# Clamped inverse decays of a gated delta-rule attention, moved from VectorE to GpSimd

## The chip, the cores and the metric

The kernel runs on all eight cores of one Trainium2 chip, as one program with one launch; each core makes 128 of the 1,024 output rows. The metric is the time on the device, in microseconds, of the slowest core. Everything is float32. Engines are named as the profile names them: PE (TensorE), DVE (VectorE), ACT (ScalarE), POOL (GpSimd) and SP (SyncE, which issues the DMAs here).

## What is computed

One layer: gated delta-rule attention with a decay per key channel, then a feed-forward part that keeps the largest 102 of 1,024 values of each row, each with a residual sum and a layer norm. The stage that matters here is the projections of the attention (cut; 16 heads of 128 channels, 512 positions for each of two sequences):

```python
q = silu(dwconv_causal(x @ Wq.T, qc_w, qc_b))        # 4 taps along the positions
k = silu(dwconv_causal(x @ Wk.T, kc_w, kc_b)) * SCALE
v = silu(dwconv_causal(x @ Wv.T, vc_w, vc_b))
a = sigmoid(x @ Wa.T + ba)                           # decay, by head and channel
beta = sigmoid(x @ Wb.T + bb)
# for each position t:
err = S @ k_t - v_t
S   = a_t * S - beta_t * err * k_t                   # S: 128 x 128 for each head
o_t = S @ q_t
```

The kernel works with the inverse decay, 1 / a = 1 + exp(-(x Wa + ba)), held below `IA_MAX` = 1e8.

## The kernel before

Each core takes a window of 512 positions that ends with its own 128 (positions ahead of the sequence are zeros). There are three stages in one program: the projections (`project`, about the first 130 us), the recurrence in 16 chunks of 32 positions (`recur`), and norm, gate, output projection and feed-forward part (`finish`).

In the projections channels lie on the 128 partitions and positions along the free dimension. The 16 heads go by in four groups of four (`HG`); `h` is the head, `hg` its group, `hh` its place in the group (0 to 3, "first" to "fourth head" below). Each engine has its own list of work, written out by hand; the lists meet in semaphores alone, and every engine takes its list strictly in order.

PE (`tensor`) makes one unit for each head and each of A, K, V, Q: a matmul of 512 columns (131 for Q) in two halves of the 256 inputs, into one of six banks of PSUM. Within a group the order is K V Q of the first head, K V Q of the second, the four A, then K V Q of the third and of the fourth (`ORDER`). A unit waits until its bank is read out (`freed`). Behind each Q unit PE does a key product of two heads back (`key_products`, L198), which waits for POOL's pair product of that head (`pr`). So the key product of a group's fourth head stands behind Q of the next group's second head, right ahead of that group's four A.

ACT (`scalar`) takes the last tap of each convolution out of PSUM (L248), and, when DVE has added the other three, forms the keys and values with Silu (L264) and the queries (L257). Behind a group's first head it also forms exp(-(x Wa + ba)) of all four heads into `ex` (L283).

DVE (`vector`) adds three taps to each of K, V and Q (L305: six of 512 columns, three of 128 for a head), makes the partner keys two heads back (`partner_keys`, L315), and once for a group a reciprocal (`leaf_decays`, L336). In the second and third head of each group it also makes two clamped inverse decays each (`inverse_decays`, L331): it reads `ex`, adds 1, takes the minimum with `IA_MAX`, and writes `ia`, 512 numbers per partition that stand four floats apart, since the four heads of a group alternate in `ia`.

POOL (`gpsimd`) multiplies neighbouring keys (`pair_products`, L405), one head behind, as soon as ACT's keys are there. In the first head of a group it scales the values of the group before (`values`, L395), in the second it forms that group's running decays (`chunk_decays`, L385 to L390), in the fourth it multiplies the inverse decays by pairs (`products`, L395) and sets aside what the outputs need (`output_decays`, L427 to L429). POOL is idle while it waits for ACT's keys in the second and third head.

The semaphore `ia` counts the clamped inverse decays: `products` waits for four more of them, and ACT's exponentials of the next group wait until the old `ex` has been read.

At the end of the stage POOL's `values` of the last group go to DVE (L1293, L1297), which starts the recurrence.

Of the kernel before, what the change touches and what calls it, by code (L numbers as in the profile page):

```python
# [20 lines left out]
ALU = mybir.AluOpType  # L21
# [10 lines left out]
IA_MAX = 1e8  # L32
LN_EPS = 1e-5

LEAF = 4
# [7 lines left out]
HG = 4  # L43
# [19 lines left out]
def project(nc, ctx, sem, parts, ps, din, scratch, keep, hooks):  # L63


    def sb(name, shape):
        return ctx.enter_context(nc.sbuf_tensor("p1_" + name, shape, F32))
# [11 lines left out]
    ex = [sb(f"ex{i}", [P, S]) for i in range(HG)]  # L79
    pr = [sb(f"pr{i}", [P, S // 2]) for i in two]  # L80
    j3, j4 = sb("j3", [P, STEPS, HG]), sb("j4", [P, STEPS, HG])
    vr, ia, ke = ([], [], [])
# [5 lines left out]
    al, dd, cio, qq, ident = (keep[n] for n in ("al", "dd", "cio", "qq", "ident"))  # L88
# [199 lines left out]
    def vector(dve):  # L288
# [26 lines left out]
            nc.vector.tensor_tensor(ke[par][:, :, 1, 0:LEAF:PAIR, hh], ke[par][:, :, 0, 1:LEAF:PAIR, hh],  # L315
                                         ps[:, KB[h % 2], 0:S // 2].rearrange("p (m t) -> p m t", m=STEPS), ALU.mult).then_inc(sig["ke"], 1)

        def inverse_decays(h):

            hg, j = divmod(h, HG)  # L320
            par = hg % 2
            dve.wait_ge(sig["a_exp"], h + 1)
            if j == 0:
                dve.wait_ge(sig["zeroed"], 4)
                if 48 * (hg // 2 - 1) + 48 > 0:
                    dve.wait_ge(sig["stored"][par], 48 * (hg // 2 - 1) + 48)
                if 3 * (hg - 2) + 3 > 0:
                    dve.wait_ge(sig["vr"], 3 * (hg - 2) + 3)
                if hg - 1 > 0:
                    dve.wait_ge(sig["cio"], hg - 1)  # L330
            nc.vector.tensor_scalar(ia[par][:, :, 0, :, j], ex[h % HG][:, :].rearrange("p (m t) -> p m t", t=LEAF),  # L331
                                         1.0, IA_MAX, ALU.add, ALU.min).then_inc(sig["ia"], 1)

        def leaf_decays(hg, part=slice(0, STEPS)):
            dve.wait_ge(sig["j4"], hg + 1)
            nc.vector.reciprocal(al[:, part, HG * hg:HG * hg + HG], j4[:, part, :]).then_inc(sig["al"], 1)  # L336
# [1 line left out]
        for h in range(H):  # L338
            hg, hh = divmod(h, HG)
            dve.wait_ge(sig["y"], 3 * h + 1)  # L340
            tap(K, h, 2)
            dve.wait_ge(sig["y"], 3 * h + 2)
            tap(V, h, 2)
            dve.wait_ge(sig["tap"], 6 * h + 1)
            tap(K, h, 1)
            dve.wait_ge(sig["tap"], 6 * h + 2)
            tap(V, h, 1)
            dve.wait_ge(sig["tap"], 6 * h + 3)
            tap(K, h, 0)
            dve.wait_ge(sig["tap"], 6 * h + 4)  # L350
            tap(V, h, 0)
            dve.wait_ge(sig["y"], 3 * h + 3)
            tap(Q, h, 2)
            if h >= 2:
                partner_keys(h - 2)
            dve.wait_ge(sig["tap"], 6 * h + 5)
            tap(Q, h, 1)
            if hh in (1, 2):
                inverse_decays(HG * hg + 2 * hh - 2)
            dve.wait_ge(sig["tap"], 6 * h + 6)  # L360
            tap(Q, h, 0)
            if hh in (1, 2):
                inverse_decays(HG * hg + 2 * hh - 1)
            if hh == 0 and hg > 0:
                leaf_decays(hg - 1)
            if h == 2:
                masked_strengths()
# [9 lines left out]
    def chunk_decays(pool, hg, steps=range(LEAVES + 1)):  # L377

        heads = slice(HG * hg, HG * hg + HG)
        A = al[:, :, heads].rearrange("p (c l) h -> p c l h", c=CHUNKS)  # L380
        D = dd[:, :, heads].rearrange("p (c l) h -> p c l h", c=CHUNKS)
        pool.wait_ge(sig["al"], hg + 1 if hg + 1 < GROUPS else GROUPS + 4)
        for l in steps:
            if l == 0:
                nc.gpsimd.tensor_scalar(D[:, :, 0], A[:, :, 0], 1.0, None, ALU.mult).then_inc(sig["d_step"], 1)  # L385
            elif l < LEAVES:
                pool.wait_ge(sig["d_step"], LEAVES * hg + l)
                nc.gpsimd.tensor_tensor(D[:, :, l], D[:, :, l - 1], A[:, :, l], ALU.mult).then_inc(sig["d_step"], 1)
            else:
                nc.gpsimd.tensor_tensor(ac[:, :, heads], D[:, :, LEAVES - 2], A[:, :, LEAVES - 1], ALU.mult).then_inc(sig["ac"], 1)  # L390

    def gpsimd(pool):
# [6 lines left out]
        def pair_products(h):  # L399
            hg, hh = divmod(h, HG)  # L400
            par = hg % 2
            pool.wait_ge(sig["silu"], 3 * h + 1)
            if h - 1 > 0:
                pool.wait_ge(sig["g_mm"], h - 1)
            nc.gpsimd.tensor_tensor(pr[h % 2][:, :].rearrange("p (m t) -> p m t", m=STEPS), ke[par][:, :, 0, 0:LEAF:PAIR, hh],  # L405
                                         ke[par][:, :, 0, 1:LEAF:PAIR, hh], ALU.mult).then_inc(sig["pr"], 1)

        def products(hg):

# [38 lines left out]
        for h in range(H):  # L448
            hg, hh = divmod(h, HG)
            if h >= 1:  # L450
                pair_products(h - 1)
            if h == 3:
                factor_products()
            if hh == 0 and hg > 0:
                values(hg - 1)
            if hh == 1 and hg > 0:
                chunk_decays(pool, hg - 1)
            if hh == 3:
                products(hg)
                if hg + 1 < GROUPS:  # L460
                    output_decays(hg)
# [1488 lines left out]
```

## Time and profile before

| | |
|---|---|
| time, median of 3 runs | 691.81 us (691.47 to 692.9) |
| the profiled execution: its own time | 690.82 us |
| its span, first to last instruction of the slowest core (core 2) | 688.8 us |
| spans of the eight cores | 682.7 to 688.8 us |
| busy: PE, PE's weight loads | 610.4 us (89%), 440.2 us (64%) |
| busy: DVE, POOL, ACT | 507.4 us (74%), 389.1 us (56%), 296.8 us (43%) |
| chain that ended last, by engine | PE 48%, no visible wait 17%, POOL 15%, DVE 13%, ACT 3% |
| clamped inverse decays on DVE (L331) | 16, of 128x512, 24.3 to 122.4 us |

The span runs from the first to the last instruction on a core; the execution's own time has some 2 us around it. Busy shares are means over three stages with different limits, so the stage of the change is read from timelines of its own. In a timeline a row is a start, a duration, an engine, a line and an operation, with output and input; "xN" merges N instructions that follow each other. In brackets stands the idle time of that engine ahead of the row, with what by the profile ended it; where two waits ended near each other the name can be the wrong one. Matmul rows come two to a matmul of float32, and a row of one unit's 512 columns lasts about 0.43 us at the full clock.

### The profile page before, as it was taken

To read this page: it belongs to the slowest core of one execution; us is meant where nothing else is said; L and a number is where in the kernel's file an instruction comes from. 1 tells how busy PE (TensorE), PEld (TensorE's weight loads), DVE (VectorE), ACT (ScalarE), POOL (GpSimd) and SP (SyncE) were. 2 spreads that over 40 slices of the span, in tenths; PEclk is the share of its full clock that TensorE was granted. 3 is DMA by queue.
4 is the path that set the end of the run, shared out by engine and by line. 5 is a ranking of instruction groups with operands and counts; after the bars stand their busy time and mean duration, and the time that the engine had idled before them with its cause. 6 is when DMAs were issued, how large, how long until landed. Compare 5 with 4: busy or idle time off the path is not lost.

```text
span 688.8 us, 16528 instructions; the slowest of 8 cores (682.7 to 688.8 us)
## 1 busy us (share of the span) xinstructions
PE 610.4 (89%) x5982; PEld 440.2 (64%) x5982; DVE 507.4 (74%) x1303; ACT 296.8 (43%) x906; POOL 389.1 (56%) x477
## 2 busy tenths in 40 slices
PE   5979898799989989999999898989998989999954
PEld 2444444567868667687786776757675757678643
DVE  3598999875757867768677787776869687743594
ACT  2886786755735344433434343333333324120101
POOL 8083946743737477685776866845574839440000
PEclk9999999989999999999999999999999999989986
DMA  8149787776175362463634523324040300450000
GB/s 254 44 112 316 206 278 236 202 220 216 37 205 145 124 215 85 147 166 109 217 109 124 177 70 123 115 71 169 2 169 2 143 33 13 140 199 1 0 0 9
DMA packets 50484, 89.64 MB, mean 130 GB/s; under 512 B 3922, under 2 KB 32083, under 8 KB 48100
## 3 DMA queue, kind: packets, MB, share of 16 engines
q1 hardware_dynamic: 50404, 88.58, 40.9%
q8 instruction: 49, 0.80, 0.5%
q14 instruction: 31, 0.25, 0.1%
HBM read 63.40 MB, written 24.84 MB: 128 GB/s over the span
## 4 chain that ended last, share of the span: by engine, by line
PE 48%; issue 17%; POOL 15%; DVE 13%; ACT 3%; DMA 2%; SPq 1%; POOLq 0%; DVEq 0%; ACTq 0%
PE ps L856 16%; DVE p_gp L1233 5%; PE ps L851 4%; PE ps L898 4%; PE ps L218 2%; PE ps L836 2%; POOL p_pr L405 2%; PE ps L862 2%; DVE p_top L1792 2%; DVE p_zw L1798 2%; PE ps L880 2%; PE ps L921 2%; POOL p_vr L395 2%; POOL p_wd L1408 2%; POOL p_pq L1408 2%
## 5 line engine op out<-in xcount | busy, mean ns | idle before, releaser
L1408 POOL TENSOR_TENSOR p_wd<-p_wd,p_rows 128x128 f32<-128x128 f32 (+2 forms) x95 | 107.5, 1132 | 85.1 <-DVE p_wd L1233 82.7
L856 PE MATMUL ps<-p_wd,p_gp 128*128 128x128 f32 x672 | 112.2, 288 | 0.0
L218 PE MATMUL ps<-p_xT,p_w 128*128 128x512 f32 (+1 forms) x256 | 96.4, 531 | 11.5 <-DMA p_w<-wpack 8.0
L1233 DVE TENSOR_TENSOR p_gp<-ps,keep_mn 128x256 f32<-128x256 f32 x224 | 101.7, 490 | 3.6 <-PE ps L851 3.6
L1096 ACT ACTIVATE p_rows<-ps 128x128 f32<-128x128 f32 (+1 forms) x128 | 39.5, 309 | 143.8 <-PE ps L836 143.1
L856 PEld LDWEIGHTS ps<-p_wd,p_gp 128*128 128x128 f32 x672 | 89.3, 192 | 14.7 <-issue 10.3
L305 DVE SCALAR_TENSOR_TENSOR p_y<-ps,p_cw,p_y 128x511 f32<-128x511 f32 (+2 forms) x144 | 79.4, 603 | 14.0 <-ACT p_y L248 13.7
L218 PEld LDWEIGHTS ps<-p_xT,p_w 128*128 128x128 f32 x256 | 46.7, 196 | 62.2 <-issue 54.3
L1237 DVE SCALAR_TENSOR_TENSOR p_u<-ps,keep_sc,p_ru 128x128 f32<-128x128 f32 x128 | 44.6, 349 | 42.8 <-PE ps L856 41.3
L1408 POOL TENSOR_TENSOR p_state<-p_state,p_decay 128x512 f32<-128x512 f32 x56 | 72.1, 1288 | 0.0
L1237 DVE SCALAR_TENSOR_TENSOR p_first<-ps,keep_sc,p_rows 128x128 f32<-128x128 f32 x128 | 45.5, 355 | 30.8 <-PE ps L856 24.0
L856 PE MATMUL ps<-p_first,p_gp 128*128 128x128 f32 x256 | 55.4, 298 | 11.3 <-DVE p_first L1237 9.6
L1408 POOL TENSOR_TENSOR p_ru<-p_rows 128x128 f32<-128x128 f32 x127 | 61.8, 490 | 0.9 <-ACT p_kt L1096 0.9
L1096 ACT ACTIVATE p_cols<-p_ke 128x128 f32<-128x128 f32 x128 | 55.8, 436 | 3.1 <-DMA p_vr<-scratch_vr 3.1
L836 PE MATMUL ps<-keep_ident,p_cols 128*128 128x128 f32 x280 | 53.8, 282 | 3.8 <-DMA p_vr<-scratch_vr 2.0
L856 PE MATMUL ps<-p_u,p_gp 128*128 128x128 f32 x224 | 50.4, 307 | 5.1 <-DVE p_u L1237 5.1
L856 PEld LDWEIGHTS ps<-p_first,p_gp 128*128 128x128 f32 x256 | 39.1, 193 | 21.3 <-issue 19.1
L1454 POOL TENSOR_TENSOR p_pd<-p_pd,p_vr 128x320 f32<-128x320 f32 x15 | 13.0, 865 | 69.0 <-DVE p_pd L1233 69.0
L851 PE MATMUL ps<-p_kk,p_ke 128*32 128x128 f32 (+7 forms) x1024 | 43.4, 241 | 9.1 <-DVE p_gq L1233 4.8
L856 PEld LDWEIGHTS ps<-p_u,p_gp 128*128 128x128 f32 x224 | 35.3, 195 | 18.5 <-DVE p_u L1237 9.8
L405 POOL TENSOR_TENSOR p_pr<-p_ke 128x256 f32<-128x256 f32 x15 | 17.7, 1181 | 50.1 <-ACT p_ke L264 50.1
L1233 DVE TENSOR_TENSOR p_wd<-p_u,p_rows 128x128 f32<-128x128 f32 x111 | 44.5, 401 | 0.0
(201 smaller groups left out, 1243.3 us busy)
## 6 DMA issues: line engine op xcount, KB each, us to landing
p_decay<-scratch_ac SPq DMA_DIRECT2D x14, 1024.0 KB, 5.4
p_w<-wpack SPq DMA_DIRECT2D x16, 512.0 KB, 11.2
p_ia<-scratch_ia SPq DMA_DIRECT2D x14, 512.0 KB, 4.1
p_ke<-scratch_ke SPq DMA_DIRECT2D x14, 512.0 KB, 4.9
p_rows<-scratch_al SPq DMA_DIRECT2D x104, 64.0 KB
scratch_ia<-p_ia SPq DMA_DIRECT2D x2, 2048.0 KB, 9.6
scratch_ke<-p_ke SPq DMA_DIRECT2D x2, 2048.0 KB, 12.0
scratch_ia<-p_ia SPq DMA_DIRECT2D x2, 1792.0 KB, 7.3
```

Source lines behind the costliest of these rows:

```text
L218: mm = nc.tensor.matmul(ps[:, BANK[u], 0:n], w[hg % 2][:, what, k, hh, :], xT[:, k, lo:S], start=(k == 0), stop=(k == KT - 1))
L305: ins = nc.vector.scalar_tensor_tensor(out=out, in0=old, scalar=cw[:, h, at + k:at + k + 1], in1=out, op0=ALU.mult, op1=ALU.add)
L395: mul = lambda o, a, b: nc.gpsimd.tensor_tensor(o, a, b, ALU.mult)
L405: nc.gpsimd.tensor_tensor(pr[h % 2][:, :].rearrange("p (m t) -> p m t", m=STEPS), ke[par][:, :, 0, 0:LEAF:PAIR, hh], ke[par][:, :, 0, 1:LE ...
L836: mm = nc.tensor.transpose(ps[:, CT, i * P:(i + 1) * P], cols[:, m % 2, i, :], ident[:, :])
L851: mm = nc.tensor.matmul(ps[32 * q:32 * q + 32, GB, P * i:P * i + HG * width[s]], leaf_rows(ke[par], q, s), side(q), start=True, stop=True)
L856: return nc.tensor.matmul(out, lhsT, rhs, start=False, stop=True, skip_group_check=True)
L898: mm = nc.tensor.matmul(ps[:, DP[j], P * i:P * i + P], kt[c % 2][rws, HG * half + i, :], ur[rws, HG * half + i, :], start=True, stop=True)
L1096: copy = lambda o, i: nc.scalar.activation(o, i, ACT.Copy)
L1233: mul = lambda o, a, b: nc.vector.tensor_tensor(o, a, b, ALU.mult)
L1237: scaled = lambda o, a, m, b: nc.vector.scalar_tensor_tensor(out=o, in0=a, scalar=sc[:, m:m + 1], in1=b, op0=ALU.mult, op1=ALU.mult)
L1408: mul = lambda o, a, b: nc.gpsimd.tensor_tensor(o, a, b, ALU.mult)
```

## The change

The four clamped inverse decays of a group are formed by POOL instead of DVE: the one of its first head in POOL's turn for the group's second head (behind the running decays), the other three in its turn for the third head (behind the pair product). The operation, its tiles, its semaphore and the waits in front of it are the same. POOL, which multiplies them afterwards, still waits for the semaphore.

```diff
 def vector(dve):
-        def inverse_decays(h):
-            hg, j = divmod(h, HG)
-            par = hg % 2
-            dve.wait_ge(sig["a_exp"], h + 1)
-            if j == 0:
-                dve.wait_ge(sig["zeroed"], 4)
...
-            nc.vector.tensor_scalar(ia[par][:, :, 0, :, j], ex[h % HG][:, :].rearrange("p (m t) -> p m t", t=LEAF),
-                                         1.0, IA_MAX, ALU.add, ALU.min).then_inc(sig["ia"], 1)
...
             tap(Q, h, 1)
-            if hh in (1, 2):
-                inverse_decays(HG * hg + 2 * hh - 2)
             dve.wait_ge(sig["tap"], 6 * h + 6)
             tap(Q, h, 0)
-            if hh in (1, 2):
-                inverse_decays(HG * hg + 2 * hh - 1)
...
 def gpsimd(pool):
+        def inverse_decays(h):
+            hg, j = divmod(h, HG)
+            par = hg % 2
+            pool.wait_ge(sig["a_exp"], h + 1)
+            if j == 0:
+                pool.wait_ge(sig["zeroed"], 4)
+                if 48 * (hg // 2 - 1) + 48 > 0:
+                    pool.wait_ge(sig["stored"][par], 48 * (hg // 2 - 1) + 48)
+                if 3 * (hg - 2) + 3 > 0:
+                    pool.wait_ge(sig["vr"], 3 * (hg - 2) + 3)
+                if hg - 1 > 0:
+                    pool.wait_ge(sig["cio"], hg - 1)
+            nc.gpsimd.tensor_scalar(ia[par][:, :, 0, :, j], ex[h % HG][:, :].rearrange("p (m t) -> p m t", t=LEAF),
+                                         1.0, IA_MAX, ALU.add, ALU.min).then_inc(sig["ia"], 1)
...
             if hh == 1 and hg > 0:
                 chunk_decays(pool, hg - 1)
+            if hh == 1:
+                inverse_decays(HG * hg)
+            if hh == 2:
+                for n in range(HG * hg + 1, HG * hg + HG):
+                    inverse_decays(n)
             if hh == 3:
                 products(hg)
```

On POOL, from the running decays behind a group's first head to the products of that group (`p_pr` is the pair product, `p_ia<-p_ex` an inverse decay, `p_ia<-p_ia` and `p_j` the products), before:

```order
L388 TENSOR_TENSOR keep_dd<-keep_dd,keep_al 128x16x4 x7
L390 TENSOR_TENSOR p_ac<-keep_dd,keep_al 128x16x4
L405 TENSOR_TENSOR p_pr<-p_ke 128x256 x2
L395 TENSOR_TENSOR p_ia<-p_ia 128x128x4 x2
L395 TENSOR_TENSOR p_j<-p_ia 128x512 x2
```

and in the changed kernel, whose line numbers differ:

```order
L368 TENSOR_TENSOR keep_dd<-keep_dd,keep_al 128x16x4 x7
L370 TENSOR_TENSOR p_ac<-keep_dd,keep_al 128x16x4
L401 TENSOR_SCALAR p_ia<-p_ex 128x128x4
L385 TENSOR_TENSOR p_pr<-p_ke 128x256
L401 TENSOR_SCALAR p_ia<-p_ex 128x128x4 x3
L385 TENSOR_TENSOR p_pr<-p_ke 128x256
L375 TENSOR_TENSOR p_ia<-p_ia 128x128x4 x2
L375 TENSOR_TENSOR p_j<-p_ia 128x512 x2
```

One inverse decay now stands ahead of the second head's row (the pair product of the head before it), and three between the two pair products that followed each other.

On DVE, in a group's second head, from the reciprocal to the third head's first taps (`p_y` are taps), before:

```order
L336 RECIPROCAL keep_al<-p_j 128x128x4
L305 SCALAR_TENSOR_TENSOR p_y<-ps,p_cw,p_y 128x511 x2
L305 SCALAR_TENSOR_TENSOR p_y<-ps,p_cw,p_y 128x510 x2
L305 SCALAR_TENSOR_TENSOR p_y<-ps,p_cw,p_y 128x509 x2
L305 SCALAR_TENSOR_TENSOR p_y<-ps,p_cw,p_y 128x128
L315 TENSOR_TENSOR p_ke<-p_ke,ps 128x128x2
L305 SCALAR_TENSOR_TENSOR p_y<-ps,p_cw,p_y 128x128
L331 TENSOR_SCALAR p_ia<-p_ex 128x128x4
L305 SCALAR_TENSOR_TENSOR p_y<-ps,p_cw,p_y 128x128
L331 TENSOR_SCALAR p_ia<-p_ex 128x128x4
```

and in the changed kernel:

```order
L320 RECIPROCAL keep_al<-p_j 128x128x4
L305 SCALAR_TENSOR_TENSOR p_y<-ps,p_cw,p_y 128x511 x2
L305 SCALAR_TENSOR_TENSOR p_y<-ps,p_cw,p_y 128x510 x2
L305 SCALAR_TENSOR_TENSOR p_y<-ps,p_cw,p_y 128x509 x2
L305 SCALAR_TENSOR_TENSOR p_y<-ps,p_cw,p_y 128x128
L315 TENSOR_TENSOR p_ke<-p_ke,ps 128x128x2
L305 SCALAR_TENSOR_TENSOR p_y<-ps,p_cw,p_y 128x128 x2
```

The two inverse decays are gone, here and in the third head; nothing else moves on DVE, and the lists of PE, ACT and SP are as before.

## Rows read from the trace of the kernel before

**Rows 1.** Chain that ended last, in order of time (start, us, what), projections.
```profile
93.60 2.58 issue
96.22 1.17 POOL p_pr L405
...
131.22 1.10 DVE p_z L1297 x2
```
**Rows 2.** Timeline of POOL: pair products of the third group, others from first, fourth.
```profile
38.90 1.51 POOL L405 TENSOR_TENSOR p_pr<-p_ke 128x256 f32<-128x256 f32 x1 [2.61 <-ACT p_ke L264]
...
92.44 1.16 POOL L405 TENSOR_TENSOR p_pr<-p_ke 128x256 f32<-128x256 f32 x1 [6.17 <-ACT p_ke L264]
96.22 1.17 POOL L405 TENSOR_TENSOR p_pr<-p_ke 128x256 f32<-128x256 f32 x1 [2.62 <-ACT p_ke L264]
...
103.98 1.14 POOL L405 TENSOR_TENSOR p_pr<-p_ke 128x256 f32<-128x256 f32 x1
...
119.56 1.15 POOL L405 TENSOR_TENSOR p_pr<-p_ke 128x256 f32<-128x256 f32 x1 [6.19 <-ACT p_ke L264]
123.34 1.17 POOL L405 TENSOR_TENSOR p_pr<-p_ke 128x256 f32<-128x256 f32 x1 [2.63 <-ACT p_ke L264]
```
**Rows 3.** Timeline of PE, third group's end: key products (L198), units around them.
```profile
98.07 0.59 PE L198 MATMUL ps<-p_pr,p_nones 128*128 128x256 f32 x2
99.19 4.15 PE L218 MATMUL ps<-p_xT,p_w 128*128 128x512 f32 x12 [0.52 <-DVE p_y L305]
105.18 0.70 PE L198 MATMUL ps<-p_pr,p_nones 128*128 128x256 f32 x2 [1.84 <-DVE p_y L305]
105.71 10.91 PE L218 MATMUL ps<-p_xT,p_w 128*128 128x512 f32 x28
```
**Rows 4.** Timeline of ACT, third and fourth group.
```profile
94.93 1.22 ACT L264 ACTIVATE p_ke<-p_y 128x512 f32<-128x512 f32 x1
...
108.36 0.69 ACT L283 ACTIVATE p_ex<-ps,p_nba 128x512 f32<-128x512 f32 x1
...
116.22 0.78 ACT L248 ACTIVATE p_y<-ps,p_cw 128x512 f32<-128x512 f32 x1 [0.94 <-PE ps L218]
...
118.31 1.18 ACT L264 ACTIVATE p_ke<-p_y 128x512 f32<-128x512 f32 x1
```
**Rows 5.** Timeline of DVE, third group, second head.
```profile
87.51 0.64 DVE L331 TENSOR_SCALAR p_ia<-p_ex 128x512 f32<-128x512 f32 x1
87.97 0.33 DVE L305 SCALAR_TENSOR_TENSOR p_y<-ps,p_cw,p_y 128x128 f32<-128x128 f32 x1
...
88.67 0.74 DVE L305 SCALAR_TENSOR_TENSOR p_y<-ps,p_cw,p_y 128x511 f32<-128x511 f32 x1
89.91 3.37 DVE L305 SCALAR_TENSOR_TENSOR p_y<-ps,p_cw,p_y 128x511 f32<-128x511 f32 x5 [0.49 <-ACT p_y L248]
```
**Rows 6.** PE, first group's end: timeline; then PE's busy time, granted clock, DMA.
```profile
49.29 0.86 PE L198 MATMUL ps<-p_pr,p_nones 128*128 128x256 f32 x2 [2.38 <-POOL p_pr L405]
49.94 12.49 PE L218 MATMUL ps<-p_xT,p_w 128*128 128x512 f32 x28
...
50.00:52.00 2.00, 2.00 (x4) 0.50 1.09 218
```
**Rows 7.** Groups of POOL by form: count, busy us, mean ns, idle before.
```profile
L405 POOL TENSOR_TENSOR p_pr<-p_ke 128x256 f32<-128x256 f32 x15 | 17.7, 1181 | 50.1 <-ACT p_ke L264 50.1
L1408 POOL TENSOR_TENSOR p_wd<-p_wd,p_rows 128x256 f32<-128x256 f32 x16 | 11.7, 731 | 24.6 <-DVE p_wd L1233 24.6
L395 POOL TENSOR_TENSOR p_ia<-p_ia 128x512 f32<-128x512 f32 x8 | 10.0, 1270 | 0.0
...
L428 POOL TENSOR_SCALAR keep_cio<-p_ia 128x128 f32<-128x128 f32 x4 | 2.1, 536 | 0.0
...
L1462 POOL MEMSET p_state<- 128x512 f32 x4 | 1.9, 527 | 0.0
...
L385 POOL TENSOR_SCALAR keep_dd<-keep_al 128x64 f32<-128x64 f32 x4 | 1.5, 377 | 0.1
```

More of the change, by code:

```diff
@@ L316, in partner_keys @@
                                          ps[:, KB[h % 2], 0:S // 2].rearrange("p (m t) -> p m t", m=STEPS), ALU.mult).then_inc(sig["ke"], 1)
-        def inverse_decays(h):
-            hg, j = divmod(h, HG)
-            par = hg % 2
-            dve.wait_ge(sig["a_exp"], h + 1)
-            if j == 0:
-                dve.wait_ge(sig["zeroed"], 4)
[L325 to L330, printed above, removed]
-            nc.vector.tensor_scalar(ia[par][:, :, 0, :, j], ex[h % HG][:, :].rearrange("p (m t) -> p m t", t=LEAF),
-                                         1.0, IA_MAX, ALU.add, ALU.min).then_inc(sig["ia"], 1)
         def leaf_decays(hg, part=slice(0, STEPS)):
```

## Prediction

> **What bounds the kernel now.** I read the chain of waits first, then the timelines of POOL, PE and ACT over one group of four heads in the projection stage, then POOL's costs by form.
>
> The chain that ended last runs through the projections along POOL: a pair product, a gap of 2.58 us, the next pair product at 96.22. At the stage's end it goes over to DVE, which at 131.22 takes the last group's values from POOL into the recurrence [rows 1]. The change touches nothing after that, so what is asked is when the stage ends.
>
> POOL's timeline shows the shape of a group [rows 2]. The pair product of a group's second head starts at 92.44, that of the third at 96.22, after 2.62 us of idling for ACT's keys. From there POOL is without a gap through the products, output decays and the fourth head's pair product, which ends at 105.12. The same idle time stands in the first group, 2.61 us, and in the last, 2.63 us.
>
> PE shows why this matters [rows 3]. It idles 1.84 us and starts the key product of the fourth head at 105.18, 0.06 us behind the end of POOL's pair product at 105.12. The row names DVE as the releaser, but DVE had nothing new for it there; the matching wait in the first group is put down to POOL [rows 6]. PE takes its work in order, so the next group's decay projections and K2, V2, Q2 (10.91 us) stand behind that key product. ACT then waits 0.94 us for PE with V2's last tap at 116.22, loads a table, and forms the next second head's keys at 118.31; POOL's pair product starts at 119.56 [rows 2, 4]. So the stage is a loop: pair product of head 1 (92.44), 3.78 us to that of head 2, 8.90 us of POOL, 0.06 to PE, 11.04 us until ACT takes V2, 3.34 us of ACT, and the same pair product a group later, 27.12 us on. DVE is not in this loop: right behind the inverse decays it waits 0.49 us for ACT's taps [rows 5].
>
> **The change part by part.**
>
> *Removed from DVE*: 16 tensor_scalars, 0.64 us each by its row; the next instruction starts 0.46 us later (87.51 to 87.97), so that is what each takes of DVE's time [rows 5], 16 x 0.46 = 7.4 us in all. I cost their removal at nothing. The two in a group's second head lie ahead of a wait for ACT of 0.49 us, and what ends that wait is PE's V2, in the loop: DVE just waits longer. The two in the third head would bring later convolutions 0.9 us earlier, but between the pair products of heads 1 and 2 ACT sets the pace: the keys at 94.93 have no idle time of ACT ahead of them [rows 4], and after them POOL is. If that cover were gone, the removal would be worth up to 7.4 us.
>
> *Added to POOL, first inverse of a group*: in the second head, behind the chunk decays. POOL idles 6.17 to 6.19 us there [rows 2], and any price below covers one instruction. The waits that move with it are for ACT's exponentials, which are made a head earlier, and for stores and products of two groups back; behind it on POOL stands only the pair product that ACT holds back anyway. Nothing.
>
> *Added to POOL, the other three*: between the pair products of heads 1 and 2, into the idle 2.62 us. Their price T decides. No row of before has a tensor_scalar of 128x512 on POOL with single elements written 16 bytes apart. Below, POOL's fill of 128x512 takes 527 ns (no input): 3 x 0.53 = 1.6 us, under 2.62, cost nothing. Above, the pair product touches two inputs of 256 single elements with steps of 32 bytes and takes 1.181 us; twice that is 2.36 us. A gain from these instructions themselves is excluded: they can only fill POOL's idle time or exceed it. The nearest rows are POOL's own tensor_scalars: 377 ns for 64 elements and 536 ns for 128, so 159 ns for each further 64, and 0.377 + 7 x 0.159 = 1.49 us for 512 [rows 7]. I take T = 1.49: same instruction, same engine. Three are 4.47 us, 1.85 us more than the idle time, and all that follows on POOL moves by 1.85 us: the third head's pair product, products, output decays, the fourth head's pair product, PE's key product behind it, and so the whole loop. In the last group it is the products and values in front of DVE's first recurrence step, to which the chain goes over from POOL [rows 1]. Four groups: 4 x 1.85 = **7.4 us**.
>
> The exponentials of the next group wait for these inverses to have read their tiles. In that group the last would end near 98.1, and the next exponentials start at 108.36 [rows 4]: nothing. SP's store of the products and its load of weights wait for the same products, and move with the loop.
>
> *PE's clock*: PE's idle time ahead of the fourth head's key product grows. The third head's key product, now at 98.07, must wait for its pair product too (97.39 + 1.85 = 99.24), so the projections behind it start 0.6 us later than 99.19 and end near 103.9; the key product moves to 107.03, and 1.84 us become some 3.1 us [rows 2, 3]. In the first group an idle time of 2.38 us was followed by a granted clock of 0.50, the lower level (1.2 GHz), and the next 28 rows of matmul took 12.49 us; in the third group, after 1.84 us, the clock stayed at the higher, 2.4 GHz, and the same work took 10.91 us [rows 3, 6]. So I take it that the second and third boundary now fall as the first does: 2 x (12.49 - 10.91) = **3.2 us**. The first already pays.
>
> *Sum*: 7.4 + 3.2 = 10.6 us. The profiled execution took 690.82 us, so 701.4 by its own time; it stands 0.99 us below the median of 691.81, and as a median I give **702.4 us**.
>
> A rule speaks for the other outcome. Above, POOL's tensor_scalars cost 2.5 ns for each further element [rows 7]. The Trainium skill, "GPSIMD Engine Reference", section 3.1, gives as the best case on this engine some 1.8 cycles for an element, 769 ns for 512. By it three inverses would be an estimated 2.3 us, inside the idle time, and the sum would be 0 instead of 10.6 us. The rows for 64 and 128 elements are against it.
>
> **The rivals.**
>
> *POOL covers them* (not slower). If T is at most 2.62 / 3 = 0.87 us, the three instructions end before ACT's keys of the third head arrive, and the loop keeps its 27.1 us: 691.8 us. For it: one input instead of two, read densely, and the fill of 512 elements in 527 ns shows that POOL can write that fast. Against it: 128 elements already take 536 ns, and the other 384 would have to pass in 0.34 us, 0.9 ns each where the rows show 2.5 [rows 7]. This is the case in which the Trainium skill's figure named above holds. Chance 0.07.
>
> *PE's clock stays up.* The same shift of 1.85 us for a group without further falls: 7.4 us, 699.2 us. For it: the idle time is cut by 4.15 us of matmuls ahead, and I know one fall after 2.38 us and none after 1.84. Against it: 3.1 us is longer than the one that fell. Chance 0.20.
>
> *Scattered writes are dear.* At T = 2.36 each group loses 3 x 2.36 - 2.62 = 4.46 us, 17.8 us in all, with the falls 21.0: 712.8 us. For it: the pair product takes 1.181 us where a dense multiplication of the same 256 elements takes 0.731 us [rows 7], so spread elements cost POOL something; here the writes are spread. The Trainium skill, "SBUF — State Buffer", section "Door 1: The DMA port swizzle", says that each access that crosses into a new 16-byte line pays, which fits these two rows; no run here shows it for writes. Against it: only the output is spread, not two inputs. Chance 0.10.
>
> *DVE was in the loop after all.* Then its 7.4 us come back, as far as 684.4 us, against whatever POOL adds. Against it: DVE waits behind the removed instructions [rows 5]. Chance 0.02.
>
> **How the numbers follow.** The forecast (T between a two-input multiplication's 1.27 us and 1.49 + 0.45 = 1.94 us, the 0.45 being the spread excess 1.181 - 0.731; clock falls at both boundaries) has a chance of 0.60; the remaining 0.01 is unnamed and slower. Its own range: 4 x (3 x 1.27 - 2.62) + 3.2 = 8.0, and 4 x (3 x 1.94 - 2.62) + 3.2 = 16.0: 699.8 to 707.8 us. Without falls the same prices start at 4.8 us, 696.6. The range goes from 696 to 711: it holds the forecast and the case without falls, and at the upper end T up to 2.2 of the dear case; it leaves out the covered case, DVE's, and part of the dear one, under 0.2 together. A measurement here tells 0.2%, 1.4 us, from no change. Slower by more: 0.60 + 0.20 + 0.10 + 0.01 = 0.91. Within: 0.07. Faster: 0.02.
>
> **What would show it.** In the profile after: POOL's tensor_scalar at some 1.5 us; no idle time on POOL ahead of the third head's pair product, which starts 5.6 us behind the second head's instead of 3.78; the same pair product from group to group in some 29 us or more instead of 27.1; PE idle some 3 us ahead of the fourth head's key product, with a granted clock of 0.5 after it in three groups; DVE without tensor_scalars of 128x512 and with longer waits for ACT; the first recurrence step near 142 us instead of 131.22; the stretch from there to the end unchanged. A tensor_scalar under 0.9 us with idle time left behind it would make the forecast wrong, and so would a third head's pair product that is late without PE's key product being late.

## The result, and the profile after

The changed kernel takes 714.24 us (709.64 to 717.38, 4 runs), beside 692.36 us (691.47 to 694.64) for the kernel before on the same chip: ratio 1.028, 95% interval 1.0222 to 1.0338 (the two medians alone give 1.032). It is slower, as forecast, but by about twice as much, and above the range.

The cores of the profiled execution of the changed kernel (first to last instruction, mean granted clock of TensorE):

```profile
core 0: 704.5 us, clock 0.965
...
core 6: 712.1 us, clock 0.941
core 7: 713.9 us, clock 0.935
```

Cores 6 and 7 lost some 8 us more at a lower clock, which happens to pairs of cores in some executions of the kernel before too, and here in two of the four times (715.68 and 717.38 us; the others are 709.64 and 712.81); so I read core 0. Its span is 16.4 us longer than that of core 0 before (688.1 us).

Next come the 16 moved instructions, grouped by form, on core 0 (count, busy us, mean ns, idle time before):

```profile
L401 POOL TENSOR_SCALAR p_ia<-p_ex 128x512 f32<-128x512 f32 x16 | 39.4, 2463 | 3.4 <-ACT p_ex L283 2.1
```

One takes 2.46 us, where the prediction took 1.49. The timeline of POOL on core 0, third group, answers [rows 2]:

```profile
93.43 2.46 POOL L401 TENSOR_SCALAR p_ia<-p_ex 128x512 f32<-128x512 f32 x1
99.59 1.15 POOL L385 TENSOR_TENSOR p_pr<-p_ke 128x256 f32<-128x256 f32 x1 [3.70 <-ACT p_ke L264]
100.82 7.58 POOL L401 TENSOR_SCALAR p_ia<-p_ex 128x512 f32<-128x512 f32 x3
108.48 1.13 POOL L385 TENSOR_TENSOR p_pr<-p_ke 128x256 f32<-128x256 f32 x1
...
116.15 1.17 POOL L385 TENSOR_TENSOR p_pr<-p_ke 128x256 f32<-128x256 f32 x1
```

Three things stand here. The single inverse at 93.43 leaves 3.70 us of idle time behind it: it costs nothing. The idle 2.62 us ahead of the third head's pair product are gone: that pair product starts 8.89 us behind the second head's, not 3.78. And the rest of POOL's stretch, from there to the fourth head's pair product, is what it was (108.48 to 116.15 is 7.67 us; before, 96.22 to 103.98 is 7.76).

The timeline of PE on core 0 over the same stretch answers [rows 3]:

```profile
109.67 1.18 PE L198 MATMUL ps<-p_pr,p_nones 128*128 128x256 f32 x2 [4.30 <-POOL p_pr L385]
110.64 5.30 PE L218 MATMUL ps<-p_xT,p_w 128*128 128x512 f32 x12
117.37 0.70 PE L198 MATMUL ps<-p_pr,p_nones 128*128 128x256 f32 x2 [1.43 <-POOL p_pr L385]
117.91 10.91 PE L218 MATMUL ps<-p_xT,p_w 128*128 128x512 f32 x28
```

The long wait of PE is now ahead of the *third* head's key product, 4.30 us. Behind it the clock falls: 12 rows take 5.30 us where they took 4.15. The windows of core 0 (length, busy us of PE, PEld, DVE, ACT, POOL with their counts, then the granted clock, the share of DMA and GB/s) show it too:

```profile
108.00:112.00 4.00, 2.33 (x4) 1.47 (x5) 4.00 (x8) 0.38 (x2) 3.92 (x4) 0.72 0.00 0
...
118.00:128.00 10.00, 10.00 (x25) 4.47 (x24) 4.49 (x9) 5.56 (x9) 9.36 (x14) 1.00 0.73 220
```

0.72 is a mean over the lower and the higher level. But PE still waits 1.43 us for POOL ahead of the fourth head's key product, so the slow rows end in time, and the 28 rows behind it run at the full clock in 10.91 us, as before. So nothing is paid for this fall. The second group shows the same, with 0.67 us of waiting left.

DVE's freed time shows as waiting. The group of its convolutions on core 0 (count, busy us, mean ns, idle time before them and what ended most of it) answers [rows 5]; before, the same group had 14.0 us of idle time ahead of it:

```profile
L305 DVE SCALAR_TENSOR_TENSOR p_y<-ps,p_cw,p_y 128x511 f32<-128x511 f32 (+2 forms) x144 | 79.5, 606 | 30.8 <-ACT p_y L248 30.2
```

Last, the chain of core 0 at the stage's end answers [rows 1]:

```profile
133.00 2.47 POOL p_ia L401
...
135.55 2.45 POOL p_ia L401
...
138.07 2.46 POOL p_ia L401
140.61 1.14 POOL p_pr L385
141.79 1.22 PE ps L198 x2
143.02 3.41 PE ps L228 x16
...
147.32 0.61 DVE p_ke L315
...
148.97 1.14 DVE p_z L1298
```

DVE's step L1298 starts at 148.97. On core 0 of the kernel before it stood at 130.68:

```profile
130.68 2.15 DVE L1297 TENSOR_SCALAR p_z<-p_vr 128x128 f32<-128x128 f32 x2 [0.56 <-POOL p_vr L395]
```

That is 18.3 us later. By groups, both on core 0, the way from the pair product of a group's second head to that of the next group takes 3.0, 5.0 and 5.1 us more, and in the last group the way to DVE's step 5.5 us more; the first of these pair products stood 0.3 us earlier. The stretch between the pair products gives 8.89 - 3.78 = 5.1 us in each. The first group gives some 2 us back, because its fall of the clock [rows 6], which cost 1.6 us, is now one of those that nothing waits for. In the last group the fall is paid in part, which the prediction did not have: no 28 rows follow there, by the timelines the key product and PE's 16 rows behind it (L228) take 1.22 and 3.62 us where they took 0.60 and 1.95, DVE waits 0.75 us for them with its partner keys, and it starts 1.25 us behind POOL's values, where it started 0.11 us behind them. The 18.3 us lie inside the 15.4 to 23.4 us that the ratio's interval gives on 692.36. DVE's first instruction of the recurrence (L1293, in the changed kernel L1294) stands at 128.97 to 130.41 us on the eight cores of the kernel before, median 129.7; the experiments below use it to say when the stage ends.

### The profile page after: what moved, and what is told of

Its sections match the earlier page's. It is cut to its first block, busy times and chain, and to the rows that moved or that the text cites. A ratio compares the mean times of both kernels' runs of the same rounds, so it can differ in the third digit from the quotient of the medians.

```text
span 713.9 us, 16528 instructions; the slowest of 8 cores (703.8 to 713.9 us)
## 1 busy us (share of the span) xinstructions
PE 630.8 (88%) x5982; PEld 451.6 (63%) x5982; DVE 499.0 (70%) x1287; ACT 297.1 (42%) x906; POOL 426.2 (60%) x493
## 4 chain that ended last, share of the span: by engine, by line
PE 49%; POOL 19%; DVE 14%; issue 14%; ACT 2%; DMA 2%; SPq 1%; POOLq 0%; DVEq 0%; ACTq 0%
PE ps L857 17%; POOL p_ia L401 6%; DVE p_gp L1234 5%; PE ps L852 5%; PE ps L899 4%; PE ps L837 3%; PE ps L863 2%; POOL p_pr L385 2%; PE ps L922 2%; PE ps L881 2%; DVE p_top L1793 2%; DVE p_zw L1799 2%; POOL p_vr L375 2%; PE ps L868 2%; POOL p_pq L1409 1%
## 5 line engine op out<-in xcount | busy, mean ns | idle before, releaser
L218 PE MATMUL ps<-p_xT,p_w 128*128 128x512 f32 (+1 forms) x256 | 111.8, 598 | 7.9 <-DMA p_w<-wpack 6.8
L857 PE MATMUL ps<-p_wd,p_gp 128*128 128x128 f32 x672 | 114.1, 291 | 0.0
L857 PEld LDWEIGHTS ps<-p_wd,p_gp 128*128 128x128 f32 x672 | 91.1, 195 | 14.7 <-issue 10.2
L218 PEld LDWEIGHTS ps<-p_xT,p_w 128*128 128x128 f32 x256 | 53.2, 221 | 67.6 <-issue 62.1
L248 ACT ACTIVATE p_y<-ps,p_cw 128x512 f32<-128x512 f32 (+1 forms) x48 | 31.2, 657 | 32.2 <-PE ps L218 32.2
```

The source lines that it names most:

```text
L218: mm = nc.tensor.matmul(ps[:, BANK[u], 0:n], w[hg % 2][:, what, k, hh, :], xT[:, k, lo:S], start=(k == 0), stop=(k == KT - 1))
L248: nc.scalar.activation(y[n % 6][:, 0:m], ps[:, bank(what, h), lo:lo + m], ACT.Identity, bias=cw[:, h, at + 4:at + 5], scale=cw[:, h, at + ...
L857: return nc.tensor.matmul(out, lhsT, rhs, start=False, stop=True, skip_group_check=True)
```

## The experiments

Ratios are to the kernel before, run on the same chip at the same time. The theory at the start: the loss is POOL's time between the pair products of the second and third head, and DVE's relief is worth nothing. The open questions: why an inverse takes 2.46 us, where the clock's term went, and whether the loop is really what the prediction says.

**1. What an instruction costs on POOL.** The kernel before, with 32 instructions of 128x512 at the end of POOL's list: with spread output (16 bytes apart) and dense output, four each.

```diff
...
+        forms = [lambda j: ts(spread(j), cells(a), 1.0, IA_MAX, ALU.add, ALU.min),
+                 lambda j: ts(dense(j), cells(a), 1.0, IA_MAX, ALU.add, ALU.min),
+                 lambda j: ts(spread(j), cells(a), 1.0, None, ALU.add),
+                 lambda j: ts(dense(j), cells(a), 1.0, None, ALU.add),
+                 lambda j: nc.gpsimd.tensor_tensor(spread(j), cells(a), cells(b), ALU.mult),
+                 lambda j: nc.gpsimd.tensor_tensor(dense(j), cells(a), cells(b), ALU.mult),
+                 lambda j: nc.gpsimd.memset(spread(j), 1.0),
+                 lambda j: nc.gpsimd.memset(dense(j), 1.0)]
...
```

> The kernel of before, with 32 added instructions of POOL of 128x512 at the end of its list, where it has nothing else to do: eight forms, four of each, in this order: add and min, written to every fourth element; add and min, written densely; add alone, spread; add alone, dense; multiplication of two inputs, spread; the same, dense; fill, spread; fill, dense. In the changed kernel the form add and min, spread, took 2.455 us by its row. Theory A (spread writes are what is dear): dense add and min falls to about 1.5 us, add alone spread stays near 2.4, the spread fill and multiplication are dearer than the dense ones (0.53 and 1.28). Theory B (the second operation is what is dear): add and min stays near 2.4 dense or spread, add alone is about 1.5 us in both.

The groups of POOL by form on core 3, in the order of the diff:

```profile
L1513 POOL TENSOR_SCALAR keep_po<-keep_pi 128x512 f32<-128x512 f32 x4 | 10.0, 2491 | 0.3
L1514 POOL TENSOR_SCALAR keep_po<-keep_pi 128x512 f32<-128x512 f32 x4 | 7.7, 1918 | 0.3
L1515 POOL TENSOR_SCALAR keep_po<-keep_pi 128x512 f32<-128x512 f32 x4 | 7.7, 2010 | 0.1
L1516 POOL TENSOR_SCALAR keep_po<-keep_pi 128x512 f32<-128x512 f32 x4 | 5.8, 1488 | 0.1
L1517 POOL TENSOR_TENSOR keep_po<-keep_pi 128x512 f32<-128x512 f32 x4 | 4.1, 1149 | 0.1
L1518 POOL TENSOR_TENSOR keep_po<-keep_pi 128x512 f32<-128x512 f32 x4 | 4.0, 1039 | 0.1
L1519 POOL MEMSET keep_po<- 128x512 f32 x4 | 3.9, 1094 | 0.1
L1520 POOL MEMSET keep_po<- 128x512 f32 x4 | 1.9, 524 | 0.1
```

One operation with dense output takes 1.488 us: the prediction's line through the rows for 64 and 128 elements ran straight to it. The real instruction has two more costs. The second operation adds 0.43 us (1.918 - 1.488), the spread output 0.52 to 0.57 us (2.010 - 1.488, 2.491 - 1.918). Together 1.49 + 0.43 + 0.57 = 2.49. (One of the four instructions behind the 2.491 took 2.71 us, the others 2.41 to 2.42; by these the spread output adds 0.50.) A single cause is not enough: neither half explains the price alone. Nor does the price come from what runs beside it in the projections: there, with DVE busy, the sixteen took 2.45 to 2.51 us. The fill shows the same addition of 0.57 us for spread output (1.094 - 0.524), a multiplication only 0.11.

The Trainium skill, "SBUF — State Buffer", section "Door 1: The DMA port swizzle", charges every access that crosses into a new 16-byte line. The rows of the fill and of the tensor_scalar agree with that for writes, some 1.0 to 1.1 ns for each of the 512 elements, and the multiplication shows that it need not come on top in full. The figure of the Trainium skill, "GPSIMD Engine Reference", section 3.1, 769 ns for 512 elements, is met by no tensor_scalar of that size here: the cheapest takes 1.488 us, so the measurement decides.

**2. The change with a cheap instruction.** The changed kernel with each inverse decay cut to 64 of 512 elements, so that DVE is relieved in full and POOL hardly loaded; the other 448 are left out and stay at 1.

```diff
-            nc.gpsimd.tensor_scalar(ia[par][:, :, 0, :, j], ex[h % HG][:, :]...
+            nc.gpsimd.tensor_scalar(ia[par][:, 0:16, 0, :, j], ex[h % HG][:, 0:16 * LEAF]...
...
```

> The changed kernel with each inverse decay on POOL cut to 64 of its 512 elements (about 0.5 us each); the rest of the inverse decays is left at 1, so the decays are not computed. Loop theory: three of 0.5 us fit into the idle 2.62 us ahead of the third head's pair product, DVE's relief of 7.4 us is worth nothing, so the time is that of before, 692 us within 1.5. Rival (DVE is in the loop): faster than before, as far as 685 us.

Ratio 0.9983 (0.9943 to 1.0023): the relief of DVE is worth nothing that can be measured. The stage ends at 128.31 to 131.88 us on the eight cores, median 129.3, as before. Two timelines of core 6 say why, POOL's and then PE's:

```profile
92.76 1.64 POOL L401 TENSOR_SCALAR p_ia<-p_ex 128x64 f32<-128x64 f32 x3
95.26 1.16 POOL L385 TENSOR_TENSOR p_pr<-p_ke 128x256 f32<-128x256 f32 x1 [0.86 <-ACT p_ke L264]
```

```profile
104.27 0.70 PE L198 MATMUL ps<-p_pr,p_nones 128*128 128x256 f32 x2 [2.65 <-POOL p_pr L385]
104.81 10.91 PE L218 MATMUL ps<-p_xT,p_w 128*128 128x512 f32 x28
```

Idle time is left ahead of the third head's pair product, the loop keeps its period (27.15 us), and what DVE gives PE turns into a longer wait for POOL, 2.65 us instead of 1.84 [rows 3]. No clock fall follows these 2.65 us on core 6, since the 28 rows take 10.91 us. On core 0 one follows 2.61 us in the second group, where the 28 rows take 12.02 us.

**3. Most of the work moved, into idle time only.** POOL forms three of four inverses in full, two in the second head's turn and one in the third's; DVE keeps the fourth, in the third head.

```diff
...
             if hh == 1:
-                inverse_decays(HG * hg)
+                for n in range(HG * hg, HG * hg + 2):
+                    inverse_decays(n)
             if hh == 2:
-                for n in range(HG * hg + 1, HG * hg + HG):
+                for n in range(HG * hg + 2, HG * hg + 3):
                     inverse_decays(n)
```

> Two inverse decays of a group on POOL in the second head's turn (2 x 2.54 = 5.1 us into 6.2 us of idle time), one in the third head's (2.54 into 2.66, start to start), the fourth on DVE. Loop theory: all is covered, 692 us within 2, though 12 of the 16 dear instructions are still on POOL. Rival (POOL's instruction costs wherever it stands, for instance by a shared port): 12/16 of the loss of 22 us, about 708 us.

Ratio 1.0003 (0.9954 to 1.0052). Twelve of the sixteen instructions run on POOL at 2.5 us each, 30 us of work, and the time stays. POOL's timeline on core 1:

```profile
86.95 5.01 POOL L422 TENSOR_SCALAR p_ia<-p_ex 128x512 f32<-128x512 f32 x2
93.15 1.17 POOL L406 TENSOR_TENSOR p_pr<-p_ke 128x256 f32<-128x256 f32 x1 [1.19 <-ACT p_ke L264]
94.40 2.56 POOL L422 TENSOR_SCALAR p_ia<-p_ex 128x512 f32<-128x512 f32 x1
97.04 1.16 POOL L406 TENSOR_TENSOR p_pr<-p_ke 128x256 f32<-128x256 f32 x1
```

Two fit ahead of the second head's pair product with 1.19 us to spare, one almost exactly between the pair products (3.89 us apart instead of 3.78). So it is not the instruction as such that costs, but where it stands.

**4. The load without the relief.** The kernel before, DVE making all inverses, and POOL forming a second copy of each into a tile that nobody reads, in the places of the changed kernel.

```diff
...
+            nc.gpsimd.tensor_scalar(dm[:, :, :, h % HG], ex[h % HG][:, :].rearrange("p (m t) -> p m t", t=LEAF),
+                                         1.0, IA_MAX, ALU.add, ALU.min).then_inc(sig["dm"], 1)
...
+            if hh == 1:
+                copies(HG * hg)
+            if hh == 2:
+                for n in range(HG * hg + 1, HG * hg + HG):
+                    copies(n)
```

> The kernel of before, whose DVE forms all inverse decays, and POOL forms them a second time into a tile of its own, in the same places of its list as in the changed kernel; nothing but ACT's next exponentials waits for these. Loop theory: POOL's time between the two pair products is the whole loss and DVE's relief is worth nothing, so the time is that of the changed kernel, 708 to 716 us. Rival (DVE's relief gave something back in the changed kernel): slower than the changed kernel by up to 7 us. Second rival (the loss comes from the wait for the inverse decays themselves, which DVE still makes early here): near 692 us.

Ratio 1.0323 (1.0218 to 1.0428), the changed kernel's loss within the intervals; the median, 720.3 us, is above the expected 708 to 716. POOL's timeline on core 0 has the same stretch, 9.03 us from pair product to pair product:

```profile
100.65 1.15 POOL L407 TENSOR_TENSOR p_pr<-p_ke 128x256 f32<-128x256 f32 x1 [3.11 <-ACT p_ke L265]
101.88 7.72 POOL L414 TENSOR_SCALAR p_dm<-p_ex 128x512 f32<-128x512 f32 x3
109.68 1.14 POOL L407 TENSOR_TENSOR p_pr<-p_ke 128x256 f32<-128x256 f32 x1
```

The loss is POOL's time: with DVE's work back in place it is there in full. The ratio's interval is too wide to say more, the traces are closer: the stage ends at 148.05 to 149.69 us here (median 149.1, without cores 2 and 3) and at 147.26 to 149.03 us in the changed kernel (148.0, without cores 6 and 7). So DVE's relief is worth about 1 us at most, and half of that stands in POOL's own stretch, 9.03 instead of 8.89 us in a group.

**5. The price that the prediction assumed.** The changed kernel with each inverse cut to 288 of its 512 elements (`0:72` steps instead of `0:16` in the diff of experiment 2); the other 224 are left out and stay at 1.

> The changed kernel with each inverse decay cut to 288 of its 512 elements (72 of 128 steps; the rest of the tile stays at 1.0, so 7/16 of the inverse decays are left out). It gives the instruction the price that the prediction assumed. Price: 496 ns at 64 elements (the run with 64 of 512) and 2455 ns at 512 give some 1.47 us at 288. What it tells: whether the rest of the prediction's sum holds once the price is right. Theory (loop on POOL, clock falls move into slack and cost nothing): pair product of the second head to that of the third in 1.25 + 3 x 1.5 = 5.8 us instead of 3.78, period about 29.1 us, stage end some 6 to 8 us later, less up to 1.6 us where the first group's fall is gone: 698 to 700 us beside a kernel before of 692.4, ratio 1.008 to 1.011. Rival, the prediction's own step: lower clock behind the second and third boundary ahead of the fourth head's key product, 12.5 instead of 10.9 us for the 28 rows behind it, ratio 1.013 to 1.016. Rival, the loss needs all the work of the changed kernel and comes in steps: ratio within 0.002 of 1.

Ratio 1.0184 (1.0122 to 1.0246), by its middle above both expected ranges, the interval reaching into that of the rival. My theory of the moment, that the clock's falls had all moved to where they cost nothing, is refuted; the step of the prediction, which I had listed as a rival, holds. POOL's timeline on core 0, and PE's:

```profile
100.03 1.15 POOL L385 TENSOR_TENSOR p_pr<-p_ke 128x256 f32<-128x256 f32 x1 [6.44 <-ACT p_ke L264]
101.26 4.60 POOL L401 TENSOR_SCALAR p_ia<-p_ex 128x288 f32<-128x288 f32 x3
105.94 1.16 POOL L385 TENSOR_TENSOR p_pr<-p_ke 128x256 f32<-128x256 f32 x1
```

```profile
107.15 0.70 PE L198 MATMUL ps<-p_pr,p_nones 128*128 128x256 f32 x2 [1.34 <-POOL p_pr L385]
114.87 0.70 PE L198 MATMUL ps<-p_pr,p_nones 128*128 128x256 f32 x2 [3.14 <-POOL p_pr L385]
115.40 12.61 PE L218 MATMUL ps<-p_xT,p_w 128*128 128x512 f32 x28
```

At 1.53 us for an inverse (4.60 / 3) the pair products are 5.91 us apart, PE waits 3.14 us ahead of the fourth head's key product (the prediction: "some 3.1 us"), the clock falls, and the 28 rows take 12.61 instead of 10.91 us. The period adds up: 27.12 + (5.91 - 3.78) + (12.61 - 10.91) = 30.95 us; between the second head's pair products of the third and fourth group 30.92 us were measured (100.03 to 130.95). The stage ends at 140.32 to 143.92 us on the eight cores, median 141.6, 11.9 us later than before. The prediction's sum at the measured price, 4 x (5.91 - 3.78) + 2 x 1.70, is 11.9 us too. Core 0 loses more, because the first group, where the prediction added nothing for the clock, pays more than before as well: PE waits 4.18 us there, and the 28 rows take 13.22 us.

**6. The loop, from its other side.** The kernel before, with the three output decays of a group moved from ahead of the fourth head's pair product to behind the values, out of the stretch that the loop runs through.

```diff
             if hh == 0 and hg > 0:
                 values(hg - 1)
+                output_decays(hg - 1)
...
             if hh == 3:
                 products(hg)
-                if hg + 1 < GROUPS:
-                    output_decays(hg)
```

> The kernel before (inverse decays on VectorE), with the three output decays of a group moved on POOL from ahead of the fourth head's pair product to behind the values, in the next group's first head; nothing is left out. Theory (the loop runs through POOL's stretch from the third head's pair product to the fourth head's): that stretch gets about 1.6 us shorter, PE's wait of 1.84 us ahead of the fourth head's key product shrinks to about 0.3, the period goes from 27.12 to about 25.6 us, and the time falls by 4 x 1.58 = 6.3 us at most, by some 4.7 us if one of the four groups hides it: ratio 0.991 to 0.994. Rival (POOL's stretch is not the loop, the loss in the changed kernel came from something that GpSimd's instructions do to the other engines): no change, ratio within 0.002 of 1.

Ratio 0.9917 (0.9877 to 0.9957): faster than the kernel before, inside the expected range. PE's timeline on core 0:

```profile
92.76 0.59 PE L198 MATMUL ps<-p_pr,p_nones 128*128 128x256 f32 x2
...
98.27 0.70 PE L198 MATMUL ps<-p_pr,p_nones 128*128 128x256 f32 x2 [0.25 <-POOL p_pr L405]
99.31 1.10 PE L218 MATMUL ps<-p_xT,p_w 128*128 128x512 f32 x2 [0.34 <-DVE p_y L305]
```

PE's wait for POOL ahead of the fourth head's key product fell from 1.84 to 0.25 us. The period is 26.1 us (61.03 to 87.13 between second heads' pair products), not the 25.6 expected: the last half microsecond goes to waits for DVE, such as the 0.34 us at 99.31. The first group's fall of the clock is gone (its 28 rows take 10.97 us). The stage ends 4.5 us earlier than before (median of the cores 125.2 us).

**7. The sixteen instructions, two and two.** The changed kernel with two inverses in the second head's turn and two in the third's (the diff of experiment 3, with `HG * hg + HG` as the end of the second loop).

> The changed kernel with the same sixteen inverse decays on POOL, placed two and two: two in the turn of a group's second head, two in that of the third; nothing is left out. Theory (only what does not fit into POOL's idle time counts): two of 2.5 us fit into the 6.17 us of the second head; in the third head 2 x 2.5 = 5.0 against 2.62 us of idle time, so pair product to pair product in about 6.3 us instead of 3.78, 2.4 to 2.6 us a group, 9.5 to 10.2 us in all, less up to 2 us in the first group whose clock fall is gone: 700 to 702.5 us, ratio 1.011 to 1.015, about half the loss of the changed kernel. Rival (the cost follows the instructions wherever they stand): as the changed kernel, ratio 1.022 to 1.034.

Ratio 1.0197 (1.0143 to 1.025), above the expected 1.011 to 1.015 and below the changed kernel. POOL's timeline on core 1, and PE's:

```profile
100.55 5.00 POOL L401 TENSOR_SCALAR p_ia<-p_ex 128x512 f32<-128x512 f32 x2
105.63 1.16 POOL L385 TENSOR_TENSOR p_pr<-p_ke 128x256 f32<-128x256 f32 x1
```

```profile
114.55 1.22 PE L198 MATMUL ps<-p_pr,p_nones 128*128 128x256 f32 x2 [3.13 <-POOL p_pr L385]
115.56 11.81 PE L218 MATMUL ps<-p_xT,p_w 128*128 128x512 f32 x28
```

POOL's part was sized right: pair products 6.32 us apart, 2.54 us more than before. The part above it is the clock again: the wait of 3.13 us stands where it did in experiment 5, the clock falls behind it, and PE pays 0.5 us in the key product and 0.9 in the 28 rows. One inverse fewer in the stretch saves 2.5 us of POOL a group and brings more than half of it back as clock. The stage ends at a median of 143.5 us, 13.8 us later than before, where the changed kernel loses 18.2.

**8. The changed kernel once more.**

> The changed kernel once more, unaltered, beside the others on one chip. Two things: its ratio, 1.024 to 1.032, and the granted clock of 0.81 that two cores showed for a long stretch in its first profile. If that belongs to the work (POOL busy without a gap beside PE), it shows on the same cores or on others again and the slowest core stands 8 to 9 us above the median of the cores; if it belongs to that chip or that execution, all eight cores end within some 3 us of each other, the span is near 705 and the ratio near 1.020.

Ratio 1.0317 (1.0246 to 1.0389), at the upper end of the expected 1.024 to 1.032, the interval overlapping the first one. The 0.81 is the granted clock of core 7 in the first profile, for instance in each 2 us from 84 to 104 us. In this profiled execution no core shows it for a long stretch, yet the cores are not within 3 us of each other: 701.1 to 712.1 us. So neither of the two outcomes came. DVE starts the recurrence between 147.13 and 148.47 us on all eight, so the stage of the change ends evenly and its loss, some 18.2 us by the medians, is the same on each core; what spreads the cores comes later. What those later differences have to do with the change stays open.

**9. What fits of the change, on top of experiment 6.** One inverse on POOL in the second head's turn, one in the third's; DVE makes the other two in the second head, none in the third.

```diff
...
             if hh == 1:
+                for n in range(HG * hg, HG * hg + 1):
+                    inverse_decays(n)
             if hh == 2:
+                for n in range(HG * hg + 1, HG * hg + 2):
+                    inverse_decays(n)
```

> The kernel with the output decays behind the values, and on top of it what fits of the change: GpSimd forms one inverse decay in the turn of a group's second head and one in that of the third, VectorE the other two in the second head; nothing is left out. With the output decays moved alone the period was 26.1 us, PE's wait ahead of the fourth head's key product 0.25 us, and VectorE ended waits of 0.3 to 0.8 us of PE and ScalarE in the third and fourth head. Theory (VectorE's relief is worth something only once it ends waits in the loop): the two that leave the third head free 0.9 us of VectorE, PE's 0.34 us ahead of the four A units goes to 0, the third head's pair product comes 0.1 us later on GpSimd, period 25.6 to 25.9 us, 0.5 to 1.5 us in all: ratio to the kernel before 0.989 to 0.992. Rival (VectorE's work is off the path here as well): period 26.1 to 26.2, ratio as without it, 0.992. Rival (GpSimd now ends the wait): the 2.5 us do not fit into the third head's 2.60 us of idle time and the period grows, ratio 0.993 or more.

Ratio 0.9846 (0.9786 to 0.9907), the best of the study and a larger gain than the expected 0.989 to 0.992. It says too much: the stage ends at a median of 123.2 us, 6.5 us earlier than before, which is 0.991, and the times of the kernel before that enter the ratio, 692.35 to 701.58 us, scatter by more than that. The interval overlaps that of experiment 6 too, so the gain over that kernel is read from the traces. PE's timeline on core 7:

```profile
99.05 0.70 PE L198 MATMUL ps<-p_pr,p_nones 128*128 128x256 f32 x2 [1.09 <-POOL p_pr L406]
99.58 10.91 PE L218 MATMUL ps<-p_xT,p_w 128*128 128x512 f32 x28
```

The period is 25.58 us (62.27 to 87.85), 0.5 us below experiment 6, and the stage ends 2.0 us earlier; PE's wait for DVE ahead of the 28 rows is gone, and PE waits for POOL again, 1.09 us. So DVE's relief is worth something once POOL's stretch is shorter; ahead of that (experiments 2 and 4) it was not.

## Why the prediction missed

The forecast was 702.4 us, range 696.0 to 711.0; 714.24 was measured. The direction and the loop were right; one term, the price of an inverse decay on POOL, was mis-sized, and because of it another, the clock's, stood in the wrong place.

- **The loop** (pair product, POOL's stretch, PE's key product and 28 rows, ACT, the next pair product): right. It grows when POOL's stretch grows (experiments 4, 5, 7), shrinks when it shrinks (6), and keeps still when the same instructions stand in idle time (3).
- **DVE's relief costed at nothing**: right for this kernel, to within about 1 us (2, 4). The wait that took its place is PE's for POOL, 2.65 us in experiment 2.
- **The first inverse of a group costed at nothing**: right; 3.70 us of idle time are left behind it.
- **The price T = 1.49 us of the other three**: the step that failed. The argument was "same instruction, same engine". The rows behind it, L385 and L428, are tensor_scalars with one operation that write runs of four neighbouring floats; the inverse has two operations, an addition and a minimum, and writes single floats 16 bytes apart. For one operation with dense output 1.49 was right (1.488); the rest, 0.43 for the second operation and some 0.5 for the spread output, is the miss. The prediction raised the spread output as a doubt (0.45 us) and never counted operations. 4 x 1.85 = 7.4 us became 4 x 5.1 = 20.4.
- **The clock, 3.2 us**: wrong for the changed kernel, right at the price it was worked out for. With inverses of 1.53 us the wait of 3.1 us, the fall and the 12.6 us came as forecast (5), but "the first already pays" was too little on core 0, whose first group's rows went up to 13.22 us. At 2.46 us the long wait moves up to the third head's key product, 4.30 us; the fall follows it there, into slack in three groups, and the first group's own fall goes too, some 2 us back. In the last group, to which the prediction gave no clock term, about 1.1 us are paid.
- **The sum with both corrected**: 20.4 - 2.0 = 18.4 us; DVE's step came 18.3 us later on core 0. That the two agree so closely is partly luck: in the last group 1.1 us of clock came in, and POOL's products and values there took 0.7 us less.

Of the rivals, "scattered writes are dear" gave 712.8 us. That is near the measured time, yet for two reasons that offset each other: its T of 2.36 us needed the second operation as well, not writes alone, and it kept the clock's 3.2 us at the second and third boundary, which were not paid. The three others are refuted: POOL did not cover the instructions, the clock did fall (at the price that this rival shares with the forecast, it was paid for, experiment 5), and DVE was not in the loop.

## What to carry to other kernels

Before an instruction is moved to another engine, look for a row there with the same number of operations and the same output step, not only the same name and size; where there is none, each difference is a term of its own and widens the range. Then count what fits into the idle time ahead of the wait that ends last, piece by piece: twelve of these sixteen instructions were free where two stood in one gap and one in the other; with three in the smaller gap, two more than it holds, the same change cost some 18 us. And a lower clock is paid only where PE is what the others wait for, so ask after every shift behind which instruction the long wait now stands.

## What was not expected of the hardware

- On POOL a tensor_scalar of 128x512 with one operation and one input (1.488 us, dense) is dearer than a multiplication that reads the same tile as both inputs (1.039 us). DVE's row for the two operations with spread output is 0.64 us, of which 0.46 count [rows 5]; POOL's is 2.46. The Trainium skill, "GPSIMD Engine Reference", section 3.1, keeps to "use DVE for elementwise" as the rule; in these rows the ratio is 2.46 / 0.64 = 3.8.
- The length of PE's wait alone does not tell whether the clock falls behind it. Waits with a fall behind them: 2.38 us [rows 6], 2.60 (experiment 3, core 1, first group: 12.61 us for the 28 rows), 3.13, 3.14, 4.30. Without: 1.84 [rows 3], 2.65 and 2.81 (experiment 2, core 6, third and first group: 10.91 us for the 28 rows). What else decides was not tried.
